# Two DMA-issuing queues exchange streams in a grid of small convolutions

**Profiler page.** How to read it: one execution, slowest core, us unless ns; L and a number is a source line. 1 busy time by engine, 2 the same in 40 slices (tenths; PEclk the granted TensorE clock), 3 DMA queues, 4 the chain that set the end, 5 groups by cost and what they waited for, 6 DMA issues and landing times.

```text
span 452.9 us, 12344 instructions
## 1 busy us (share of the span) xinstructions
PE 400.9 (89%) x5098; PEld 197.5 (44%) x5098; DVE 305.2 (67%) x563; ACT 189.1 (42%) x283; POOL 214.2 (47%) x403
## 2 busy tenths in 40 slices
PE   5899999979999797986676799999789999997984
PEld 3344444435454353543333344444344554444442
DVE  4598988436685355869667779968327683348775
ACT  2156533535435336465000345522615434347463
POOL 9166767955656434300000167658856584333300
PEclk8699999989999999999895899999969999999999
DMA  6056678857879448430000056579666797443601
GB/s 220 1 140 174 140 179 230 180 125 172 174 161 153 107 90 174 99 65 1 1 0 1 7 153 147 138 194 194 137 129 128 136 182 137 87 94 66 105 2 46
DMA packets 27303, 52.87 MB, mean 117 GB/s; under 512 B 11633, under 2 KB 13297, under 8 KB 27249
## 3 DMA queue, kind: packets, MB, share of 16 engines
q1 hardware_dynamic: 14416, 30.24, 28.7%
q0 software_dynamic: 12544, 21.14, 22.8%
q10 hardware_dynamic: 288, 0.72, 0.4%
HBM read 12.81 MB, written 0.52 MB: 29 GB/s over the span
## 4 chain that ended last, share of the span: by engine, by line
PE 48%; DVE 23%; DMA 11%; SPq 9%; issue 5%; ACT 3%; DVEq 0%; ACTq 0%
PE bank L559 31%; PE bank L603 16%; DMA inp<-cell_out 10%; SPq L492 8%; DVE cell_out L953 6%; DVE cell_out L947 3%; DVE inp L922 3%; DVE inp L709 2%; ACT act_out L760 2%; DVE w_heavy L808 1%; DVE normed L853 1%; DMA raw<-weights_in 1%; DVE inp L716 1%; DVE inp L919 1%; SPq L471 1%
## 5 line engine op out<-in xcount | busy, mean ns | idle before, releaser
L539 POOL DMA_DIRECT2D inp<-cell_out x320 | 172.2, 547 | 155.8 <-DVE cell_out L953 153.5
L559 PE MATMUL bank<-inp,w_heavy 128*32 128x512 f16 (+1 forms) x1536 | 143.7, 390 | 11.2 <-DMA inp<-cell_out 11.2
L760 ACT ACTIVATE act_out<-bank,bias 128x512 f32<-128x512 f32 x160 | 104.8, 687 | 89.9 <-PE bank L603 49.5
L953 DVE TENSOR_TENSOR cell_out<-act_out,cell_out 128x512 f16<-128x512 f32 x156 | 107.5, 695 | 47.2 <-ACT act_out L760 43.1
L559 PE MATMUL bank<-inp,w_light 96*32 96x512 f16 (+2 forms) x1440 | 116.2, 386 | 15.2 <-DVE inp L922 12.7
L559 PEld LDWEIGHTS bank<-inp,w_heavy 128*32 128x32 f16 (+1 forms) x1536 | 65.6, 104 | 80.2 <-issue 27.2
L559 PEld LDWEIGHTS bank<-inp,w_light 96*32 96x32 f16 (+2 forms) x1440 | 58.5, 102 | 71.8 <-issue 17.9
L754 ACT ACTIVATE cell_out<-bank,bias 128x512 f16<-128x512 f32 x56 | 38.8, 694 | 101.1 <-PE bank L559 82.8
L603 PE MATMUL bank<-cell_out,w_first 32*128 32x512 f16 x1296 | 72.1, 378 | 0.0
L529 POOL DMA_DIRECT2D shifts<-inp x48 | 30.1, 634 | 55.3 <-DMA inp<-cell_out 55.3
L947 DVE CAST cell_out<-act_out 128x512 f16<-128x512 f32 x100 | 42.8, 428 | 14.2 <-ACT act_out L760 13.4
(11 more groups left out here) (51 smaller groups left out, 171.0 us busy)
## 6 DMA issues: line engine op xcount, KB each, us to landing
inp<-cell_out SPq DMA_DIRECT2D x96, 72.2 KB, 3.5
inp<-cell_out SPq DMA_DIRECT2D x96, 71.2 KB, 3.7
raw<-weights_in SPq DMA_DIRECT2D x8, 672.0 KB, 5.5
inp<-cell_out POOLq DMA_DIRECT2D x128, 36.1 KB, 3.1
raw<-weights_in SPq DMA_DIRECT2D x8, 576.0 KB, 4.7
inp<-cell_out POOLq DMA_DIRECT2D x128, 35.1 KB, 3.2
shifts<-inp POOLq DMA_DIRECT2D x16, 144.5 KB, 3.1
inp<-cell_out POOLq DMA_DIRECT2D x32, 72.2 KB, 4.2
```

The source lines that it names most:

```text
L539: pool.dma_start(to, source).then_inc(signal, 16)
L559: last = pe.matmul(bank[j % BANKS][p:p + m, :], home[i][0:rows, w:w + m], source[:, off:off + PAIRS, dx:dx + SIDE], start=n == 0, stop=n = ...
L760: act.activation(act_out[:, n % T_RING, :], bank[j % BANKS][:, :], ACT.Relu, bias=bias[:, col + part[k]:col + part[k] + 1], scale=1.0 / W_ ...
L953: dve.tensor_tensor(low, t, high, ALU.subtract).then_inc(cell_written, 1)
```

**Old kernel.**

| | before |
|---|---|
| time, median of two runs | 455.82 us (455.5 to 456.13) |
| profiled execution, time / span | 454.83 / 452.9 us |
| busy: PE, DVE, ACT, POOL | 400.9, 305.2, 189.1, 214.2 us |
| moves `inp<-cell_out` issued by SP | 192 of 71 to 72 KB + 96 more |
| moves `inp<-cell_out` issued by GpSimd | 320, 256 of them of 35 to 36 KB |
| shifts issued by GpSimd | 48 |
| chain that ended last | PE 48%, DVE 23%, DMA 11%, SPq 9% |

**Task.**

```python
# x: 8 images, 16 channels, 32 x 32
x = x + grid(gn(x), L0_W, L0_b)
x = x + conv3x3(gn(x), L1_K)
x = x + gates(gn(x))
x = x + grid(gn(x), L3_W, L3_b)

def grid(input, W, b):            # 4 columns x 4 rows of cells
    for col in range(4):
        for row in range(4):
            if col == 0:   ins = [input] if row == 0 else [outs[row - 1][-1]]
            elif row == 0: ins = [outs[0][0], outs[1][1]]
            elif row == 3: ins = [outs[3][0], outs[2][-1]]
            else:          ins = [outs[row][0], outs[row + 1][1], outs[row - 1][-1]]
            # 3x3 conv of the inputs, + bias, relu, split in (right, up, down)
            outs[row] = cell(W[col, row], b[col, row], ins)
    return outs[3][0]
```

**Patch.** GpSimd issues the moves of the up stream and still the shifts; SP issues those of down and right, and down is first where both are ready. The lists are sorted by the job that a move needs, stably, so the order of streams holds among moves of one job. Semaphores keep their names: right still counts on `pool_moved`.

```diff
             found = []
-            for s in streams_out(c, r):
+            for s in sorted(streams_out(c, r), key=[DOWN, UP, RIGHT].index):
                 tc, tr = target(c, r, s)
-                if tc == COLS or tc == 0 or (queue == "pool") != (s == RIGHT):
+                if tc == COLS or tc == 0 or (queue == "pool") != (s == UP):
                     continue
```

**Effect.** Change in run time: +1.4%.

The changed kernel takes 459.7 us (median of 11 runs, 456.13 to 462.2), the kernel before beside it 455.16 us (10 runs, 448.87 to 458.89). The ratio is 1.0139 with a 95% interval of 1.0086 to 1.0192: slower by some 4.5 us by the medians and 6 us by the ratio, where 449 us was forecast.

The account below looks back on a forecast made before the run. PE sets the pace, with 11.2 us of waits for transfers; about 8 us of waiting gone and some 2 us of clock give 446 us, less a third of the gain: 449 us, range 441 to 458.

Parts of the forecast that it names:

- late down streams hold up cells (1,2) and (2,2): At cells (1,2) and (2,2), PE stands still four times until mostly the down stream lands, 11.2 us together, the longest 4.2.
- up's four moves ahead of them: On SP, a middle cell's down moves going before its up moves are issued about 4 x 0.63 = 2.5 us earlier.
- the waiting that goes there: At PE's four waits for transfers, three shorten by 2.5 us and one by 0.6, about 8 us of waiting gone.
- The forecast's full gain, 446 us: Whole kernel: about 8 us less waiting and some 2 us from the clock give 446 us before anything is spent again.
- The waits for packing in the last column: Waits for DVE's packing lie mostly in the last column, whose down stream is copied, and were to stay.
- 2 us more from TensorE's clock: In stretches with waits, granted clock 0.93 and 0.95 against 1.00 elsewhere; shorter waits should bring some 2 us back.
- both streams have places to spare, so I take off a third of the gain: Right on SP ahead of the next half's down, up behind GpSimd's shifts: both can come later, costing a third of the gain.
- The way named for a slower end: Right's eight issues (5 us) and the shifts behind them expose about 2.5 us per heavy cell, giving 466 us.
- four heavy cells: The cells where the slower end would expose about 2.5 us each, costing what was to be gained.
- The other cost that the forecast named: On GpSimd, up moves queue behind shifts that wait for right to land; no separate size given.

**Why the prediction was wrong.**

The main cause: with right on SP, the down streams that the next cells wait for stand behind right's moves in SP's queue. Issuing down ahead of up, with the queues left alone, made the kernel 8 to 11 us quicker (443.3 us against 454.5); exchanging the queues as well gave back 16 us (459.7 us). With the exchange in columns 1 and 2 alone, and down still first, the kernel took 459.0 us, as long as with the whole change. And with nothing but 96 tiny moves added to SP in these columns, 512 bytes each, the quick kernel went from 443.3 to 464.8 us. These kernels move nearly the same quantity (52.9 MB each). A down stream that is written waits 2.2 us for SP's first issue in the kernel before (behind up), 0.2 us when down goes first, and 2.4 to 2.5 us again once SP has right or the tiny moves to issue.

- The forecast said that late down streams hold up cells (1,2) and (2,2), and that up's four moves ahead of them cost 4 x 0.63 = 2.5 us each. That was right. It priced the waiting that goes there at 8 us, and in the changed kernel the waits there fell from 11.2 to 3.2 us; in the kernel with the order alone PE's waits for transfers are 3.2 us in all. The forecast's full gain, 446 us, is close to the 443.3 us of the order alone. The waits for packing in the last column stayed, as it said (12.7 and 14.2 us in all).
- It counted on 2 us more from TensorE's clock, as the two stretches with waits had a granted clock of 0.93 and 0.95, against 1.00 elsewhere. The runs do not show that gain. In the changed kernel's profile the stretch from 305 to 332 us rose from 0.95 to 1.00 and the one from 75 to 100 us from 0.93 to 0.94, but the one from 125 to 155 us, where a new wait stands, fell from 1.00 to 0.94. Nor was it 1.00 everywhere else: from 332 to 400 us, right behind the longest wait, the kernel before had 0.97. Over whole executions the changed kernel had 0.953 to 0.973 (median 0.958) and the kernel before, in seven executions, 0.949 to 0.965 (median 0.957).
- The step that failed is "both streams have places to spare, so I take off a third of the gain". It asked whether right and up can come later, and not what stands behind them in SP's queue. For PE they can: at its waits in the changed kernel right had landed at least 28 us and up at least 11 us before. A down stream has little time to spare, even that of (2,0), which is needed four places on: in the kernel before it left at once and had landed 1.8 us before PE came to it. SP went from 195 to 281 us of issuing (the sum of its records for these moves, 288 and 416), at 12 moves for a middle cell. At the end of a row of middle cells comes a short cell, 3.5 us after the one before, and its down moves find eight right moves and a weight load still to be issued: 5.8 us late for (2,0), after which PE stood still 3.92 us. The price taken off was a third of about 10 us; it was 16.
- Right's spare time has an end too, which the forecast did not look for: its buffer in `cell_out` has to be free for the cell after the next of its half. With right's moves put one cell later on SP, in a kernel of 462.3 us, ScalarE waited 47.0 us in all for these buffers where it had not waited, and the kernel took 469.7 us.
- The way named for a slower end, right's eight issues exposed, was the right mechanism. It was put at four heavy cells, 2.5 us each; if these are the four that had waited, they got quicker (13.98 to 10.54 us for the first). The new wait that stands behind right is at another heavy cell, (2,1), fed by a short cell: its step went from 10.86 to 15.74 us in the first grid and from 9.96 to 11.57 in the second.
- The other cost that the forecast named, up behind shifts that wait for right, is real but small here. With the shifts put two cells later the step to (1,0) of the second grid fell from 5.0 to 3.0 us, and the kernel still took 462.3 us. It becomes large when GpSimd has more to do: with half of right given back to it, SP was free (down waited 0.24 us), up of column 0 waited 8.9 us behind the shifts, and the kernel took 466.2 us.

The Trainium skill, "DMA: Bandwidth & Descriptors", section "Issuing engines are not separate DMA queues", says that issuing from several engines saves only the time to initiate a DMA, usually small relative to the DMA itself. That issuing time is what is at stake agrees with these runs. That it is small holds for one move (0.59 us against 3.0 us to landing, medians of SP's moves in the changed kernel) and not for a queue with twelve of them for each cell.

Open: the exchange in column 0 alone, added to the kernel before, cost 1.35% (458.7 us), although the down streams of columns 1 and 2 waited no longer for SP there (2.1 us against 2.2); on top of the exchange in columns 1 and 2 it added nothing that was measured (459.7 against 459.0 us). In its trace the down moves of (1,0) leave within 2 us of their write but land 6.6 to 9.6 us after the last issue, against 2.4 to 4.8 before, beside up and shifts that now run at that time. The whole change has this too: 3.18 of its 8.5 us of new waits are at (1,1), for a down stream of (1,0) that left 0.3 us after its write and landed 11.3 us after it (6.7 before). This crowding is read from the traces and was not isolated. Putting the shifts later made the exchange in column 0 alone 465.8 us, so the shifts by themselves are not the reason.

**What to carry to other kernels.**

Price an in-order issuing queue by what its most urgent move finds in front of it, at each place of the program: count the moves for each unit of work times the spacing that the trace shows, and look above all at short units that follow long ones. A change that does two things at once, here an order and an exchange, is best split: one half gained 1.8%, the other lost more than that. Slack of the stream that is moved says nothing about the stream that must now wait behind it, and it ends where the buffer that it leaves is needed again.

**What the runs showed of the hardware.**

A move's hold on SP did not depend on its size here. In the kernel with the order alone and the 96 tiny moves (duration in ns as least, median, most):

```profile
L500 SPq DMA_DIRECT2D scratch<-zeros x96: 508/590/1572, 65.8 to 422.6; - x96
...
L496 SPq DMA_DIRECT2D inp<-cell_out x288: 507/590/1925, 36.4 to 436.6; - x144
```

512 bytes held it 590 ns in the median, as moves of 35 to 72 KB did. Right's moves of column 0 and of the middle rows landed a little sooner from issue when SP issued them than when GpSimd did (2.8 us in the changed kernel against 3.1 before, for those of 36.1 KB). That gave PE nothing, as right was not what it waited for.
